# Joint pass of graph attention and linear attention: edge lists two tiles ahead, column maxima turned ahead of the sums, weights in two buffers

### What is the reference?

```python
e = leaky_relu(al_s[src] + al_d[dst], 0.2)          # 4 heads
m = segment_max(e, dst); ex = exp(e - m[dst])
alpha = ex / (segment_sum(ex, dst)[dst] + 1e-16)
out = segment_sum(h[src] * alpha, dst)
# linear attention, same pass
k_dash = (d**-0.25 * k) @ proj.T
k_prime = exp(k_dash - diag - k_dash.max()) + EPS
context = k_prime.T @ v; k_sum = k_prime.sum(over nodes)
```

### What does the change do?

Edge lists are loaded two tiles ahead, in quarter 3 and no longer in quarter 1. Column maxima of set u+1 are turned on TensorE ahead of the sums of set u; VectorE does the subtraction of set u first in its quarter, and the logits of set u+1 right behind it; ScalarE makes the weights right behind the result of the set before. Weights are made in place of the logits, in two buffers that alternate by set.

```diff
--- before.py
+++ after.py
@@ -764,7 +764,7 @@
             rel, far = s.sb2("rel", [P, 24]), s.sb("far", [P, 24])
             pick = [s.sb(f"pick{b}", [P, 24], I32) for b in range(3)]
             pen, ald = s.sb("pen", [P, 24, SG]), s.sb2("ald", [P, 4 * P])
-            z, wt, zmax = s.sb("z", [P, SLOT, GH * SG]), s.sb("wt", [P, SLOT, GH * SG]), s.sb("zmax", [P, P])
+            wt, zmax = s.sb2("wt", [P, SLOT, GH * SG]), s.sb("zmax", [P, P])
             mcol, dg, den, rden = s.sb("mcol", [P, 1]), s.sb("dg", [P, P]), s.sb("den", [P, 1]), s.sb("rden", [P, 1])
             outb = s.sb("outb", [P, D])
             zbank, num = s.bank("zbank"), [s.bank(f"num{i}") for i in range(2)]
@@ -784,6 +784,11 @@
         def set_of(t, quarter):
 
             u = 4 * (t - 1) + quarter
+            return u if merged and 0 <= u < SETS else None
+
+        def next_set(t, quarter):
+
+            u = 4 * (t - 1) + quarter + 1
             return u if merged and 0 <= u < SETS else None
 
         @blk.sync
@@ -821,6 +826,8 @@
                 if merged:
                     load_edges(0)
                 load_xt(0)
+                if merged:
+                    load_edges(1)
                 sp.dma_start(pad[:, :], io["pad_rows"]).then_inc(c_in, 16)
                 if merged:
                     sp.dma_start(offs[:, :], io["group_offsets"].partition_broadcast(P)).then_inc(c_in, 16)
@@ -831,8 +838,8 @@
                             load_xt(t + 1)
                         if merged and quarter == 0 and t < NT:
                             load_ald(t)
-                        if merged and quarter == 1 and t + 1 < NT:
-                            load_edges(t + 1)
+                        if merged and quarter == 3 and t + 2 < NT:
+                            load_edges(t + 2)
                         u = set_of(t, quarter)
                         if u is not None and u >= 1:
                             store(u - 1)
@@ -956,7 +963,7 @@
 
                 def weights(u):
                     act.wait_ge(shift_done, u + 1)
-                    wf = wt[:, :, :].rearrange("p c n -> p (c n)")
+                    wf = wt[u % 2][:, :, :].rearrange("p c n -> p (c n)")
                     act.activation(wf, wf, ACT.Exp).then_inc(wt_done, 1)
 
                 if merged:
@@ -966,6 +973,8 @@
                         u = set_of(t, quarter)
                         if u is not None and u >= 1:
                             result(u - 1)
+                        if u is not None:
+                            weights(u)
                         if t < NT and quarter < 2:
                             k_copy(t, quarter)
                         if merged and quarter == 2 and t + 1 < NT:
@@ -974,8 +983,6 @@
                             v_copy(t, quarter - 2)
                         if quarter == 3 and 1 <= t <= NT:
                             scales(t - 1)
-                        if u is not None:
-                            weights(u)
                         if quarter < 3 and 1 <= t <= NT:
                             exps(t - 1, 2 * quarter)
                         if quarter == 3 and t < NT:
@@ -1108,8 +1115,9 @@
                     t, i = u // 4, u % 4
                     dve.wait_ge(rows_in[i], 16 * SLOT * (u // 4 + 1))
                     dve.wait_ge(pen_done, t + 1)
-                    if u:
-                        dve.wait_ge(shift_done, u)
+                    if u >= 2:
+                        dve.wait_ge(num_full, u - 1)
+                    z = wt[u % 2]
                     head = min(SLOT, RING - place(u, 0))
                     for a, n in ((0, head), (head, SLOT - head)):
                         if n:
@@ -1144,9 +1152,8 @@
 
                 def shift(u):
                     dve.wait_ge(mrow_full, u + 1)
-                    if u:
-                        dve.wait_ge(num_full, u)
-                    dve.tensor_tensor(wt[:, :, :].rearrange("p (c g) n -> p c (g n)", g=2), z[:, :, :].rearrange("p (c g) n -> p c (g n)", g=2),
+                    z = wt[u % 2]
+                    dve.tensor_tensor(z[:, :, :].rearrange("p (c g) n -> p c (g n)", g=2), z[:, :, :].rearrange("p (c g) n -> p c (g n)", g=2),
                                       zbank[:, P:2 * P].unsqueeze(1).to_broadcast([P, 3, P]), ALU.subtract).then_inc(shift_done, 1)
 
                 def denominator(u):
@@ -1166,39 +1173,36 @@
                     penalty(0)
                 for t in range(NT + 2):
                     for quarter in range(4):
-                        u = set_of(t, quarter)
+                        u, nx = set_of(t, quarter), next_set(t, quarter)
                         if u is not None:
                             if u >= 1:
                                 denominator(u - 1)
-                            else:
-                                logits(0)
-                            column_max(u)
+                            shift(u)
                         if t >= 2 and quarter < 2:
                             rescale(t - 2, 2 * quarter)
+                        if quarter == 3 and merged and 0 <= t < NT and t:
+                            penalty(t)
+                        if nx is not None:
+                            logits(nx)
                         if quarter == 3 and 1 <= t <= NT:
                             running_max(t - 1)
-                        if u is not None:
-                            shift(u)
                         if t >= 2 and quarter < 2:
                             rescale(t - 2, 2 * quarter + 1)
                         if merged and quarter == 2 and t + 1 < NT:
                             indices(t + 1)
-                        if u is not None and u + 1 < SETS and not (quarter == 3):
-                            logits(u + 1)
                         if quarter < 3 and 1 <= t <= NT:
                             maxima(t - 1, 2 * quarter)
+                        if quarter == 3 and t < NT:
+                            k_low(t, 0)
+                            k_low(t, 1)
+                        if nx is not None:
+                            column_max(nx)
                         if quarter == 2 and 1 <= t <= NT:
                             row_max(t - 1)
                         if quarter == 3:
                             if 1 <= t <= NT:
                                 scale_values(t - 1)
-                            if merged and 1 <= t < NT:
-                                penalty(t)
-                            if u is not None and u + 1 < SETS:
-                                logits(u + 1)
                             if t < NT:
-                                k_low(t, 0)
-                                k_low(t, 1)
                                 diag(t)
                 if merged:
                     denominator(SETS - 1)
@@ -1290,7 +1294,7 @@
                     for c in range(3):
                         for i, (a, n) in enumerate(HALF):
                             for g in range(2):
-                                mm = pe.matmul(num[i][64 * g:64 * g + 64, 0:n], wt[:, 2 * c + g, :], rows[:, place(u, 2 * c + g), a:a + n],
+                                mm = pe.matmul(num[i][64 * g:64 * g + 64, 0:n], wt[u % 2][:, 2 * c + g, :], rows[:, place(u, 2 * c + g), a:a + n],
                                                start=(c == 0), stop=(c == 2), tile_position=(0, 64 * g), skip_group_check=True)
                     mm.then_inc(num_full, 1)
 
@@ -1299,15 +1303,13 @@
                     index_turns(0)
                 for t in range(NT + 2):
                     for quarter in range(4):
-                        u = set_of(t, quarter)
+                        u, w = set_of(t, quarter), next_set(t, quarter)
                         if u is not None:
-                            edge_turn(u)
+                            edge_spread(u)
                         if t >= 2 and quarter < 2:
                             contexts(t - 2, 2 * quarter)
                         if t < NT:
                             product(t, quarter)
-                        if u is not None:
-                            edge_spread(u)
                         if t >= 2 and quarter < 2:
                             contexts(t - 2, 2 * quarter + 1)
                         if merged and quarter == 2 and t + 1 < NT:
@@ -1319,6 +1321,8 @@
                         if quarter == 3 and t < NT:
                             k_turns(t, 0)
                             k_turns(t, 1)
+                        if w is not None:
+                            edge_turn(w)
                         if u is not None:
                             edge_sums(u)
                 pe.wait_ge(vsum_done, NT)
```

### What did one profiled run look like?

How to read it: one execution, slowest core, us unless ns; L and a number is a source line. 1 busy time by engine, 2 the same in 40 slices (tenths; PEclk the granted TensorE clock), 3 DMA queues, 4 the chain that set the end, 5 groups by cost and what they waited for, 6 DMA issues and landing times. The chain is left out here.

```text
span 4665.5 us, 67390 instructions
## 1 busy us (share of the span) xinstructions
PE 3909.5 (84%) x23483; PEld 3135.2 (67%) x23484; DVE 2155.9 (46%) x4835; ACT 1170.8 (25%) x2391; POOL 1349.7 (29%) x1368
## 2 busy tenths in 40 slices
PE   6764989889888589996999668877887749999998
PEld 5663666666666378885999644544544439999997
DVE  6852555555555444443222134444444444444544
ACT  1231333323333233332111022212221122222222
POOL 1113655555555200000000144555554301111110
PEclk8886999999999789998999879899898979999999
DMA  5764666666666333334566466677766530000000
GB/s 210 252 243 140 221 201 221 212 208 206 219 212 206 121 140 135 135 135 128 79 77 80 125 223 235 241 242 256 245 236 233 174 114 23 20 27 20 27 20 13
DMA packets 239566, 729.56 MB, mean 156 GB/s; under 512 B 75503, under 2 KB 80650, under 8 KB 230995
## 3 DMA queue, kind: packets, MB, share of 16 engines
q1 hardware_dynamic: 151315, 351.47, 24.7%
q0 software_dynamic: 88000, 374.95, 24.6%
HBM read 642.07 MB, written 145.41 MB: 169 GB/s over the span
## 5 line engine op out<-in xcount | busy, mean ns | idle before, releaser
L873 POOL DMA_INDIRECT k_rows<-tab,k_pick x576 | 592.5, 1029 | 481.5 <-PE k_num L1293 333.4
L1996 POOL DMA_INDIRECT m_rows<-tab,m_e x500 | 487.1, 974 | 504.1 <-PE m_out L2289 347.9
L1293 PE MATMUL k_num<-k_rows,k_wt 128*64 128x384 f32 (+1 forms) x2400 | 443.2, 515 | 48.5 <-issue 46.2
L1293 PEld LDWEIGHTS k_num<-k_rows,k_wt 128*64 128x64 f32 x2400 | 175.0, 143 | 267.4 <-issue 253.9
L2289 PE MATMUL m_out<-m_rows,m_wt 128*32 128x384 f32 x2000 | 245.9, 536 | 65.0 <-issue 41.4
L133 PE MATMUL g_prod<-g_w_hi,g_h_h 128*128 128x384 f32 x800 | 269.5, 337 | 1.5 <-DVE g_h_l L1594 1.5
L135 PE MATMUL g_prod<-g_w_hi,g_h_l 128*128 128x384 f32 x800 | 267.5, 334 | 0.0
L134 PE MATMUL g_prod<-g_w_lo,g_h_h 128*128 128x384 f32 x800 | 267.3, 334 | 0.0
L2269 PE MATMUL m_pj<-m_w,m_at 128*128 128x384 f32 x600 | 242.2, 561 | 28.2 <-DVE m_x L2091 22.0
L133 PE MATMUL f_prod<-f_w_hi,f_a_h 128*128 128x512 f32 x600 | 244.0, 407 | 0.0
L135 PE MATMUL f_prod<-f_w_hi,f_a_l 128*128 128x512 f32 x600 | 235.5, 392 | 0.0
(11 more groups left out here) (292 smaller groups left out, 8908.0 us busy)
## 6 DMA issues: line engine op xcount, KB each, us to landing
agg<-k_outb SPq DMA_DIRECT2D x100, 384.0 KB
f_a_in<-agg SPq DMA_DIRECT2D x100, 384.0 KB
h<-f_e SPq DMA_DIRECT2D x25, 1024.0 KB, 4.1
g_h<-h SPq DMA_DIRECT2D x25, 1024.0 KB, 12.5
tab<-q_xn SPq DMA_DIRECT2D x25, 388.5 KB, 6.0
tab<-g_row SPq DMA_DIRECT2D x25, 385.5 KB, 4.8
m_own<-tab SPq DMA_DIRECT2D x25, 385.5 KB
q_x<-in_x SPq DMA_DIRECT2D x25, 384.0 KB, 6.3
```

What stands on the lines that cost most here:

```text
L873: pool.indirect_dma_start(rows[:, place(u, n), :], None, dram["tab1"], at, bounds_check=bound, oob_is_err=False).then_inc(rows_in[i], 16)
L1293: mm = pe.matmul(num[i][64 * g:64 * g + 64, 0:n], wt[:, 2 * c + g, :], rows[:, place(u, 2 * c + g), a:a + n], start=(c == 0), stop=(c == 2 ...
L1996: pool.indirect_dma_start(rows[:, place(h, c) + k, :], None, tab, bass.IndirectOffsetOnAxis(ap=e[h % 4][:, 0, k * SLOTS + c:k * SLOTS + c ...
```

### What were the times without the change?

| | before |
|---|---|
| median of 3 runs | 4654.68 us (4653.8 to 4679.91) |
| profiled execution, its span | 4667.23 us, 4665.5 us |
| TensorE busy over the span | 3909.5 us, 84% |
| VectorE, ScalarE, GpSimd busy | 2155.9, 1170.8, 1349.7 us |
| sums of weighted rows, line 1293 | 443.2 us busy, x2400 |
| gathers of rows, line 873 | 592.5 us busy, x576 |

### Did it help?

Change in run time: +0.63%.

The changed kernel takes 4686.76 us (median of 19 runs, 4671.01 to 4714.06) against 4656.31 us for the kernel before, measured beside it in as many runs: ratio 1.0063, 95% interval 1.0046 to 1.0081. It is slower by about 30 us, where 80 us less were forecast. The profiled execution took 4685.31 us with a span of 4683.6 us.

What follows compares the result with a forecast made beforehand. TensorE was taken to set the pace of the joint pass. Savings of 60 us (weights and logits) and some 20 us (lists) made 80 us, 4655 - 80 = 4575 us, range 4540 to 4625.

Steps and rivals of the forecast that it cites:

- What bounds the pass: Joint pass: TensorE sets the pace, one set takes about 10.5 us, TensorE idles 1.1; closing every gap gives at most about 113 us.
- Weights and logits off TensorE's path: Joint pass: sums waiting for weights (46.2 us) and maxima's turn waiting for VectorE's logits (15.9 us); 60 us counted as saved.
- the moved list block: List loads from quarter 1 to 3: index turn's 45 us wait becomes about 28 us of stall; some 20 us saved.
- one stall of 1.1 us per tile in quarter 0: Quarter 0: late store delays weights to 8.7 us, against some 7.6 us of TensorE work ahead of its sums.
- The strongest way to the other side: Joint pass: rows land late or the late store holds weights; each set waits 1 us more, time about 4700 us.
- late rows: A set's last three gathers start only when an older set's sums free the ring, so rows may land late.
- a late store that holds the weights longer: The late store holds the weights 4 us longer per tile, so each set waits 1 us more.

### Why was the prediction wrong?

**The main cause.** The change forecast to save 80 us made the kernel 0.63% slower because its list part put SyncE's block of 18 list loads, about 22 us long, ahead of the store of quarter 3. With the lists alone moved, the kernel before took 4731.49 us for 4655.45 (ratio 1.0170). With all of the change but the lists moved, it took 4612.77 us for 4649.29 (0.9913). The gain was there, and the list part took it back and more. The block costs in two ways. It makes the store late, and while it runs the other engines start late on what TensorE has finished. A tile of four quarters takes 47.6 us in the changed kernel and 43.4 us when the same loads are split into three parts, each behind its quarter's store. With the block in one piece but shortened to 9.9 us by constant offsets, so that the store is on time and the late starts remain, it takes 45.5 us. So about half of the 4.1 us goes with the late store and half with the late starts; the split is rough, as the shorter block is another block.

**What bounds the pass: right where nothing holds it.** The forecast was that TensorE sets the pace of the joint pass and idles 1.1 us of 10.5 per set. The pass is longer than it was taken to be: from VectorE's first denominator of a set to its last it runs from 439 to 1593 us in the kernel before, and not from 400 to 1480; that is 11.66 us per set. Once the store is not late, TensorE is the bound: with the lists spread over three quarters the pass takes 10.89 us per set, and TensorE is busy 190.27 of 200 us. In the changed kernel a second bound lies as close. It is the chain of the result of quarter 2 on ScalarE, the list block on SyncE, the store of quarter 3 behind it, and the result of quarter 0, which needs the stored buffer: 28.4 us on average, for two quarters that take TensorE 19.4 us when nothing holds them.

**Weights and logits off TensorE's path: right in kind, 37 to 58 us where 60 were forecast.** The forecast was that the sums no longer wait for weights and the turn of the maxima no longer for logits. Those waits fell from 48.5 to 15.9 us and from 15.9 to 2.5 us (beside one of 7.3 us put down to issue). Weights start 1.3 to 1.5 us after the denominator in quarters 2 and 3. The new order without the list part, lists read one tile ahead as before, is worth 36.5 us by the medians; in the two profiled executions the pass is 58 us shorter.

**The step that failed: the moved list block, priced as one stall of 1.1 us per tile in quarter 0.** The forecast was that moving the block from quarter 1 to quarter 3 makes the store late for quarter 0, that TensorE has contexts to do meanwhile, and that 28 us of stall so replace 45. It put nothing on quarters 2 and 3. A late store in quarter 0 did come; what it costs was wrong. The loads written in quarter 1 start in quarter 0, 3.0 us in, and ran alongside quarters 0 and 1, which hold the contexts (23.5 us with the new order and the lists one tile ahead). Moved by two quarters, they run alongside quarters 2 and 3, which hold no contexts and take 19.4 us when free. The same 20 to 22 us stick out by 4 us more.

With the lists alone moved this made TensorE wait 136.8 us for weights, in 24 waits, 5.7 us each and not 1.1. TensorE also worked more at its lower clock level: the granted clock was 0.92 in a stretch of 200 us where the kernel before had 0.97, and after such a wait the 24 products of one set's sums took 5.78 us for 4.11. The forecast had no term for that. In the changed kernel ScalarE's wait for the stored buffer rose from 84.0 to 197.0 us, but TensorE hardly stands still in quarter 0 (0.45 us per tile). It idles 2.1 us in quarter 2 and 2.4 us in quarter 3, beside the block, and over the tile 4.97 us, as long as in the kernel before (5.05 us). The faster quarters 2 and 3 become, the longer quarter 0 waits. The working was loose as well: 45 less 28 is 17, and it was carried as some 20.

**A wait that the forecast did not name: the spread for the column maxima.** The new order has the maxima turned ahead of the sums, to be reduced on VectorE and spread back at the head of the next quarter. On VectorE they stand behind the maxima of the feature maps, for which it waited 3.2 to 5.2 us in quarter 2 of each of 20 tiles; TensorE waited 65.0 us ahead of the spread. The Trainium skill (Perfetto Trace Analysis, "Tensor Engine Instruction (MATMUL, LD_WEIGHTS)") calls VectorE's queue strictly first in, first out; the trace agrees, with the column maxima at 1175.87 us right behind the maxima that started at 1174.41. But taking this wait away by itself gives nothing: with the column maxima taken first these waits fell to 6.4 us, and the time rose to 4734.47 us, since TensorE then waited 79.2 us for weights behind the same store, and the chain through that store grew from 28.4 to 31.0 us.

**The strongest way to the other side** was named as late rows or a late store that holds the weights longer, 1 us more per set, and was put at about 4700 us (100 us on 4575 would be 4675). The store is part of it. The rows are not: VectorE waited for gathered rows 3 times, 13.4 us in all. A time within 1% of the kernel before, on either side, had the chance 0.17; 0.78 on faster was too much for a sum that rests on a stall sized for one quarter alone.

**What stays open.** Why VectorE and ScalarE start late after TensorE while SyncE issues list loads. It is not the register reads, since with constant offsets 134.3 us of such waits ahead of the maxima of the feature maps are left (106.9 us in the changed kernel). It went with the place of the block, which is an association and not a cause shown.

### What carries over to other kernels?

A queue that issues loads and stores in order is a resource with a busy time of its own: before moving a block of loads, lay its issue time against the work that runs beside it at the new place, and ask which store stands behind it and which buffer that store frees. If a buffer's release closes a loop over the tile, making other engines faster only moves the wait; look for the loop first. Ask too what TensorE's clock does after a long wait: the wait was not the whole price here. Splitting the block behind each quarter's store, or issuing the store from the engine that made the data, gave 1.6% and 1.9% here against the kernel with the block ahead of the store.

### What was not expected of the hardware?

SyncE needs 22.4 us on average to issue 18 small list loads with offsets read into registers, and 9.9 us for the same loads at constant offsets: more than half of the block goes with the register reads and not with the loads.

The Trainium skill (DMA: Bandwidth & Descriptors, "Issuing engines are not separate DMA queues") says that starting transfers from several engines only saves the sequencer's issue time, which it calls usually small relative to the transfer. The second half does not hold here: 22.4 us of issuing stood ahead of a store that freed its buffer 2.9 to 3.8 us after its own issue, and with one store per set moved to ScalarE the kernel took 4586.11 us, 1.9% under the changed one.

While SyncE issues the lists, VectorE and ScalarE often start 1 us to 6 us after TensorE's recorded end, and in the changed kernel often within 0.1 us of SyncE's next load (1174.41 and 1174.43 us in one tile; 34 of 60 such waits, but 5 of 24 in the kernel before). In the kernel before, all 24 waits of VectorE and ScalarE of over 1 us with the label "remote" between 480 and 1450 us have a list load in them or within 2 us, where by chance it would be about half, as the loads with 2 us on each side cover 54% of that time. In the changed kernel it is 48 of 60, with the lists one tile ahead 28 of 33, and with constant offsets 20 of 38, where the loads so widened cover 29%.
